# Attention units with the products with V one unit behind, two exps buffers, and side pieces around the second scores

## The diff under test

The products with V of unit U - 1, not U - 2, close unit U; the exponentials alternate between two buffers instead of three (the third was borrowed from the MLP's h). The side pieces form two lumps: oT, h, qk and tok between the two scores of a unit, and maxT, v, proj and the first h chunk of the batch after next behind the second scores. Copies o_T move one unit earlier, q/k tiles go to units 3 to 7 instead of 2 and 4 to 7, tok pieces to 7, 9, 11 and 13 instead of 7, 8, 10 and 12.

```diff
     nxt, done = b + 1 < B, b > 0
     bm, pm = pair_of_unit(b, U)
-    if U < 2:
-        yield "h", b + 1, U + 1
     if bm < B:
         yield "mx", bm, pm, 2 * (U % 2)
     yield "st", b, U, 0
-    if U % 4 == 2 and (U > 2 or done):
-        yield ("oT", b, U // 4 - 1) if U > 2 else ("oT", b - 1, 3)
-    if nxt and U in (2, 4, 5, 6, 7):
-        yield "qk", b + 1, (2, 4, 5, 6, 7).index(U)
+    if U % 4 == 1 and (U > 1 or done):
+        yield ("oT", b, U // 4 - 1) if U > 1 else ("oT", b - 1, 3)
+    if U < 2:
+        yield "h", b + 1, U + 1
+    if nxt and U in (3, 4, 5, 6, 7):
+        yield "qk", b + 1, (3, 4, 5, 6, 7).index(U)
+    if done and U in (7, 9, 11, 13):
+        yield "tok", b - 1, (7, 9, 11, 13).index(U)
+    yield "st", b, U, 1
     if U % 4 == 2 and (U < 14 or nxt):
         yield "maxT", b + U // 14, (U // 4 + 1) % 4
     if nxt and U in (8, 10, 12, 14):
         yield "v", b + 1, (8, 10, 12, 14).index(U)
+    if done and U in (9, 11, 13, 15):
+        yield "proj", b - 1, (9, 11, 13, 15).index(U)
     if b + 2 <= B and U == 15:
         yield "h", b + 2, 0
-    if done and U in (9, 11, 13, 15):
-        yield "proj", b - 1, (9, 11, 13, 15).index(U)
-    if done and U in (7, 8, 10, 12):
-        yield "tok", b - 1, (7, 8, 10, 12).index(U)
-    yield "st", b, U, 1
     if bm < B:
         yield "mx", bm, pm, 2 * (U % 2) + 1
     if done and U in (8, 10, 12, 14):
         yield "chan", b - 1, (8, 10, 12, 14).index(U)
-    if U > 1 or done:
-        yield ("av", b, U - 2) if U > 1 else ("av", b - 1, U + 14)
+    if U > 0 or done:
+        yield ("av", b, U - 1) if U > 0 else ("av", b - 1, 15)
...
-        spare = E[:, 1, :, :].rearrange("p h q -> p (h q)")
+        spare = E[:, 0, :, :].rearrange("p h q -> p (h q)")
...
-        def e_of(G, hd):
-            if G % 3 < 2:
-                return E[:, G % 3, hd, :]
-            return T["h_mlp"][0][:, hd // 2, hd % 2, NTOK:3 * NTOK].bitcast(F32)
...
-                if hds[0] == 0 and G >= 3:
-                    act.wait_ge(s_av, G - 2)
+                if hds[0] == 0 and G >= 2:
+                    act.wait_ge(s_av, G - 1)
...
-                    act.activation(e_of(G, hd), st_slots[n % NST][:], ACT.Exp,
+                    act.activation(E[:, U % 2, hd, :], st_slots[n % NST][:], ACT.Exp,
...
-                    m = pe.matmul(av[32 * hd:32 * hd + 32, :], V[:, b % 2, j, 4 * g + hd, :], e_of(16 * b + U, hd),
+                    m = pe.matmul(av[32 * hd:32 * hd + 32, :], V[:, b % 2, j, 4 * g + hd, :], E[:, U % 2, hd, :],
...
-            weighted(B - 1, 14)
             weighted(B - 1, 15)
```

## What the kernel has to compute

```python
h = _modulate(_layernorm(x), shift_msa, scale_msa)
qkv = h @ W_qkv + b_qkv
scores = jnp.einsum('blhd,bmhd->bhlm', q * scale, k)
attn = jax.nn.softmax(scores, axis=-1)
o = jnp.einsum('bhlm,bmhd->blhd', attn, v).reshape(b, l, c)
x = x + gate_msa * (o @ W_proj + b_proj)
```

## Baseline

| | |
|---|---|
| median of 3 runs | 1848.11 us (1846.28 to 1851.59) |
| profiled execution: time, span | 1850.5 us, 1848.8 us |
| TensorE busy | 1590.7 us (86%) |
| VectorE busy | 1198.7 us (65%) |
| ScalarE busy | 1005.6 us (54%) |
| GpSimd busy | 489.2 us (26%) |
| reduce for the maxima (L1354) | 768 of 684 ns each |
| exponential (L1157) | 768 of about 600 ns each |
| scores for the maxima (L1267) and transposed (L1283) | 768 each, 411 and 395 ns |
| products with V (L1295) | 137.6 us, mean 605 ns |

### Profiler output for the unedited kernel

How to read it: one execution, slowest core, us unless ns; L and a number is a source line. 1 busy time by engine, 2 the same in 40 slices (tenths; PEclk the granted TensorE clock), 3 DMA queues, 4 the chain that set the end, 5 groups by cost and what they waited for, 6 DMA issues and landing times. The chain is left out here.

```text
span 1848.8 us, 29248 instructions
## 1 busy us (share of the span) xinstructions
PE 1590.7 (86%) x10136; PEld 787.7 (43%) x10136; DVE 1198.7 (65%) x2920; ACT 1005.6 (54%) x1905; POOL 489.2 (26%) x816
## 2 busy tenths in 40 slices
PE   5797385888988994898988999999999589998898
PEld 1344133233324662233325566666666223332565
DVE  4577635688875746688875765445544668887565
ACT  1311103687785563677784555545556367778463
POOL 2111403435642024344541000000003233564100
PEclk9999996899999996899999999999999789999999
DMA  8300003101101102100102102020000210110000
GB/s 205 84 1 2 1 16 95 32 21 28 40 15 36 36 9 83 35 22 24 40 30 59 36 1 65 1 65 24 13 1 23 68 34 22 26 40 30 1 27 26
DMA packets 44235, 65.43 MB, mean 35 GB/s; under 512 B 13020, under 2 KB 31820, under 8 KB 44090
## 3 DMA queue, kind: packets, MB, share of 16 engines
q1 hardware_dynamic: 39290, 60.69, 12.1%
q0 software_dynamic: 4800, 2.87, 0.6%
HBM read 39.56 MB, written 2.39 MB: 23 GB/s over the span
## 5 line engine op out<-in xcount | busy, mean ns | idle before, releaser
L1354 DVE TENSOR_REDUCE a_minus_max<-a_mx 128x1 f32<-128x512 f32 x768 | 492.3, 684 | 105.7 <-PE a_mx L1267 100.5
L1931 DVE TENSOR_TENSOR m_hidden_parts<-m_hidden,m_hidden_parts 128x512 f16<-128x512 f32 x216 | 148.7, 690 | 294.2 <-ACT m_hidden L1744 294.0
L1157 ACT ACTIVATE a_exp_scores<-a_st 128x512 f32<-128x512 f32 x516 | 275.4, 600 | 104.1 <-PE a_st L1283 101.5
L1744 ACT ACTIVATE m_hidden_parts<-m_hidden,mlp_b 128x512 f16<-128x512 f32 x216 | 148.2, 686 | 196.6 <-PE m_hidden L81 196.5
L1267 PE MATMUL a_mx<-k_stack,q_stack 54*128 54x512 f16 x768 | 161.0, 411 | 87.2 <-DVE a_minus_max L1354 52.1
L1805 PE MATMUL m_out<-m_w_even,m_hidden_parts 128*128 128x288 f16 x1728 | 232.2, 286 | 0.0
L81 PE MATMUL m_hidden<-h_mlp_parts,w_parts 128*128 128x512 f16 x864 | 216.1, 387 | 8.3 <-PEq L879 8.3
L1805 PEld LDWEIGHTS m_out<-m_w_even,m_hidden_parts 128*128 128x128 f16 x1728 | 169.0, 98 | 64.7 <-issue 0.6
L1283 PE MATMUL a_st<-q_stack,k_stack 55*128 55x512 f16 x768 | 148.9, 395 | 26.3 <-ACT h_or_qk L1138 25.5
L1157 ACT ACTIVATE h_mlp_parts<-a_st 128x512 f32<-128x512 f32 x252 | 134.8, 599 | 47.7 <-PE a_st L1283 46.4
L1667 POOL TENSOR_TENSOR m_ln_rstd<-m_ln_var_eps,minus_half 128x4 f32<-128x4 f32 x11 | 12.3, 1121 | 535.5 <-DVE m_ln_var_eps L1853 535.5
(11 more groups left out here) (306 smaller groups left out, 2433.9 us busy)
## 6 DMA issues: line engine op xcount, KB each, us to landing
k_stack<-qk_parts SPq DMA_DIRECT2D x252, 36.0 KB
raw_weights<-in_w SPq DMA_DIRECT2D x6, 1152.0 KB, 5.6
q_stack<-qk_parts SPq DMA_DIRECT2D x108, 54.0 KB
ada_weights<-in_ada_w SPq DMA_DIRECT2D x2, 1944.0 KB, 16.5
raw_weights<-in_w SPq DMA_DIRECT2D x3, 1296.0 KB, 6.1
m_w_raw<-in_w SPq DMA_DIRECT2D x3, 1296.0 KB, 6.4
raw_weights<-in_qkv_w SPq DMA_DIRECT2D x3, 864.0 KB, 5.1
raw_weights<-in_w SPq DMA_DIRECT2D x18, 144.0 KB, 5.9
```

What stands on the lines that cost most here:

```text
L1157: act.activation(e_of(G, hd), st_slots[n % NST][:], ACT.Exp, scale=float(D) ** -0.5 / ROW_ONE).then_inc(s_str, 1)
L1354: dve.tensor_reduce(MX[:, (4 * b + p // 2) % 2, at0:at0 + 1], mx_slots[n % NMX][:], AX_X, ALU.max, negate=True).then_inc(s_mmr, 1)
L1744: a = act.activation(to, hb[f % 3][:], ACT.Gelu_apprx_tanh, bias=b1[:, n, f:f + 1], scale=1.0 / WS)
L1931: dve.tensor_tensor(Hs[:, 1, f % 3, :], g32[:, F % 2, :], Hs[:, 0, f % 3, :], ALU.subtract).then_inc(s_hs, 1)
```

## Measured

The kernel needs nearly the same time, 0.34% less.

| | before | after |
|---|---|---|
| median | 1848.11 us | 1841.7 us (1840.81 to 1843.85, 7 runs) |
| profiled execution: time, span | 1850.5, 1848.8 us | 1843.85, 1842.1 us |
| TensorE busy | 1590.7 us | 1592.3 us (86%) |
| ScalarE busy | 1005.6 us | 1000.5 us (54%) |

The ratio of after to before is 0.9966, with a 95% interval of 0.9955 to 0.9977: 0.34% faster. Every engine does the same work as before; what changed is when. The costliest groups of the page after answer to the table of before: line, engine, operation, tiles, count | busy us, mean ns | idle us before them and what ended it. (The 137.6 us for the products with V in the table of before hold only the 1032 products of 1536 that read two of its three buffers, so the 206.9 us here aren't an increase.)

What follows compares the result with a forecast made beforehand. The prediction took TensorE to set the pace, waiting mostly for ScalarE. V tiles and units 10 to 14 win 6 us, layer tails 3, units 0 to 2 lose about 3: 6 us faster, 1842 us, 8 times in 10 between 1829 and 1854.

Steps and rivals of the forecast that it cites:

- Units 0 to 2: Each batch's first attention units: most of the 7.1 us of h-copy waits returns as other ScalarE waits, costing about 3 us.
- the 9.8 us: Time taken for units 0 to 2 without a q/k tile before the change, against about 10.1 us after.
- V tiles behind the second scores, and units 10 to 14: Waits for V tiles and units 10 to 14: about 0.5 us a batch won, 6 us over 12 batches.
- little can be won in units 4 to 9: Units 4 to 9: little gain, since the next batch's first maxima wait in unit 10 for the q stack's transfers.
- The ends of the layers: Behind each layer's last unit: one product unit of 1.06 us instead of two, about 1 us a layer, 3 us.
- One unit behind is no gain in steady state: Products with V throughout the units: their number stays the same, so the shorter lag wins nothing in steady state.
- The strongest way to the other side: ScalarE, with o_T and h ahead of its second exponentials, holds unit 2 by 1 us a batch: 1860 us; slower 0.16.

## Looking back

### Why the prediction was right in its time and wrong in its terms

The forecast was 1842 us, and 1841.7 us was measured. Of its three terms one held in size, and the errors of the others largely cancelled: that the time came out so near was luck.

The main cause of the 6.4 us is the place of the h chunks at the turn from one batch to the next, behind the first scores of units 0 and 1. The nine turns, units 15 to 3, are 7.6 us shorter over the whole kernel; with the h chunks moved alone they were 6.8 us shorter, and the kernel took 1844.86 us. The rest needs the shorter lag, the products with V one unit behind instead of two: with the products two units behind again and all else as changed, the kernel took 1847.17 us, as its turns were still 7.0 us shorter than before but the lumps cost 4.5 us in units 4 to 14 of the last batches. And the shorter lag needs the h chunks' place: with the h chunks alone put back it took 1870.57 us. The later q/k tile keeps the turns short beside the short lag: with the tile alone put back into unit 2 they lost 4.5 us. With the h chunks, the q/k tiles and the lag changed, and the other side pieces left as before, the kernel took 1841.06 us (beside 1850.14 us of the kernel before in the same runs): these three carry all of the gain. The lumps won nothing that shows: beside that kernel they cost 4.0 us in units 4 to 14 of the last batches and gave 1.6 us at the ends of the layers.

- Units 0 to 2 were forecast to lose 3 us: TensorE's wait for the h copies was to come back as other waits for ScalarE, 10.1 us without a q/k tile against 9.8 before. They came back as 1.5 us a turn (0.25, 0.36, 0.32 and 0.58 us) in place of 2.3 us, and the turns gained 0.5 to 0.7 us where a q/k tile follows and 1.3 us in the last batch. The step that failed is the 9.8 us. The last batch has no q/k tile, and from the first piece of its unit 0 to that of unit 3 the kernel before took 11.1 us and the changed one 9.8 (first layer; before, then after):

```profile
506.98 0.66 PE L1217 MATMUL a_st<-identity,normalized 128*128 128x128 f32 x4
...
518.10 0.39 PE L1267 MATMUL a_mx<-k_stack,q_stack 54*128 54x512 f16 x2
506.89 0.39 PE L1262 MATMUL a_mx<-k_stack,q_stack 54*128 54x512 f16 x2
...
516.72 0.39 PE L1262 MATMUL a_mx<-k_stack,q_stack 54*128 54x512 f16 x2
```

So the hand count for after was near, and that for before 1.3 us too low. It comes out if the tile's whole time on TensorE, 1.8 us, is taken off the 11.6 us of the batch ahead. But the tile added only 0.47 us to unit 2 of before (3.84 us with it, 3.37 in the last batch) and adds 1.15 us to unit 3 (2.58 us before without it, 3.73 after with it), since it runs in time in which TensorE otherwise waits for other engines.
- V tiles behind the second scores, and units 10 to 14, were forecast to win 6 us. They won nothing: in the second and third batches units 10 to 14 differ by 0.01 to 0.05 us in sum, as one unit's gain (-0.71 us) is the next one's loss (+0.65), and over all 12 batches they are 1.1 us longer. The order only moved TensorE's time there from unit to unit, and the waits of the V tiles for VectorE (1.8 us over 178 us of the first layer) had been counted as if nothing else would wait in their place: with the V tiles and the rest of the lumps left where they were, these waits stood at 1.8 us as before, and the kernel was no slower. Unit 8 won 0.36 us, and unit 9 gave back part of it or more in five of the six middle batches. The first maxima of the next batch wait behind it for the stacked q, and in the second batch of the first layer unit 10 begins 24.77 us behind unit 4, before and after. That half of the forecast, that little can be won in units 4 to 9, held.
- The ends of the layers were forecast to win 3 us by having one product unit less behind the last scores, and the last unit and the products behind it won 1.0 us a layer (4.65 us before, 3.67 after). The size is right, the reason given only half of it: the shorter lag by itself, all side pieces as before, won 0.45 us a layer there, and the rest came with the projection that went behind the last scores at the same time.
- "One unit behind is no gain in steady state" held: with the products two units behind again and all else as changed, every turn changed by 0.06 us at most. Yet that kernel took 1847.17 us, 5.5 us more. The units show 3.2 us more at the ends of the layers and 2.2 us more in their first batches; the starts the forecast left out.
- The strongest way to the other side, ScalarE holding TensorE by h and o_T in one unit, at 1860 us, is real. It is what the shorter lag does with all side pieces as before (1863.61 us) and what the change does with the h chunks put back (1870.57 us), part of it by half clock. The chunk behind the first scores is what keeps it out of the changed kernel.

What the forecast didn't have at all is TensorE's clock, whose granted level in the traces is full or half. Each layer starts at half clock, 1.2 GHz, and the first batches are 4.0 us shorter, nearly all of it in the second and third layers (2.4 and 1.8 us), where the time at half clock fell from 20.4 and 19.3 us to 12.4 and 12.5. Busy time and granted clock of the third layer's start, after (us, then PE, PEld, DVE, ACT, POOL busy, PEclk, DMA share, GB/s):

```profile
1472.50:1481.50 9.00, 8.13 (x36) 2.37 (x34) 5.22 (x10) 7.00 (x12) 2.30 (x2) 0.50 0.00 0
1481.50:1487.00 5.50, 4.78 (x34) 1.53 (x31) 4.03 (x7) 3.55 (x7) 1.03 (x2) 1.00 0.01 1
```

Full clock came 9 us behind the first scores; before it took 12.5 us, of which TensorE was busy for 9.32. The first stretch of half clock lasted 10.2 us in the second and third layers after, 13.7 before. It was 10.2 us too with the shorter lag alone, with the lumps undone, and with the q/k tiles alone put back; with the products two units behind it was 13.7 to 17.1 us. So it mostly goes with the lag, whose products with V begin one unit earlier; with the h chunks alone put back, though, it was 17.1 us at the shorter lag. Why the clock rises when it does isn't shown. Units 0 to 3 of the first batches gained 1.4 and 1.0 us in these two layers. The later q/k tile isn't the reason: in the second layer the six first matmuls of the tile took 2.82 us at half clock in unit 2 before, and 1.51 us in unit 3 after, but with the tile alone put back these units were no longer than after (0.2 us less in all three layers). Another 1.7 us each came in units 9 and 10, where a second stretch of half clock was shorter. The profiled execution of the kernel with the lumps undone doesn't have that part, and by its median that kernel was as fast, so it probably isn't what decides.

The clock also took 3.5 us back: from the last transposed scores of the first layer to the first maxima of the second, 153.4 us became 156.9. The end of the first layer, in the profiled execution of after:

```profile
561.50:566.70 5.20, 2.80 (x25) 1.85 (x24) 3.97 (x12) 1.76 (x3) 3.33 (x9) 1.00 0.01 2
566.70:580.40 13.70, 10.07 (x33) 4.43 (x34) 4.09 (x9) 4.03 (x6) 3.05 (x4) 0.50 0.18 52
```

In the kernel before the half clock at this place lasted 3.4 us. It seems not to be tied to the change: the profiled executions with the q/k tiles alone put back, and with the lumps undone, have such a stretch of 13.7 us at the end of the third layer, and 3.4 us or none at the end of the first. The profiled execution was also the slowest of seven (1843.85 us), so the median may not hold it; what set it there stays open.

### What to carry to other kernels

Where two engines work through one list in order, price a side piece by what it adds to a unit that has it over the same unit without it, in the trace, not by its own busy time: a q/k tile of 1.8 us added 0.47 us in one unit and 1.15 us in another. Put a piece that a second engine must copy behind the work which that engine is to do for the first one, so that the copy runs under something; and look who else lands on that engine in the same unit, since the copies of h and o_T, in one unit, made a loss of 22 us in one order and stand within a gain of 6 us in another. A shorter lag between stages is worth nothing in steady state here, and pays only at a stage's start and end.

### What the hardware showed that was not expected

TensorE fell to half clock without a long pause. With the h chunks put back it was busy for 4.81 of 7.90 us, its longest idle time in them 1.15 us, and then ran 6.8 us at 1.2 GHz, in which eight products took 1.94 instead of 1.06 us. A turn of that kernel lost 2.0 us against the changed one where the clock stayed up, and up to 4.4 us where it fell. The Trainium skill, in "TensorE: Matmul & The Clock Gate", section "A second HAM failure mode: psum-queue depth-cycling", tells of a kernel in which short idle times between groups of matmuls made the clock swing between its two levels; this trace agrees, with those numbers beside it.
